# Graph network: 384 of 784 edge tiles sorted on chip instead of 352, and 50 rounds with gathers instead of 54

## The diff under test

One constant is larger by 32 tiles:

```diff
-SORTED = 352
+SORTED = 384
 GROUP = 8
 ROUNDS = (E // TE + 1 - SORTED + GROUP - 1) // GROUP
```

## The computation

```python
dst = jnp.minimum((3125 * jax.random.uniform(..., (100000,)) ** 2.0).astype(jnp.int32), 49999)
_o = jnp.argsort(dst, stable=True)      # the edges come sorted by dst; src is uniform
...
m_in = jnp.concatenate([h[src], h[dst], edge_attr], axis=1)
msg = jax.nn.relu(m_in @ msg_w1 + msg_b1) @ msg_w2 + msg_b2
agg = jax.ops.segment_sum(msg, dst, num_segments=h.shape[0])
```

## Where the time went without the edit

| | before |
|---|---|
| time, median of 3 runs (lowest, highest) | 3470.83 us (3460.67, 3476.32) |
| time of the profiled execution | 3476.77 us |
| its span | 3475.0 us |
| TensorE matmul (PE) busy | 3133.7 us, 90% |
| VectorE (DVE) busy | 1663.7 us, 48% |
| ScalarE (ACT) busy | 1252.4 us, 36% |
| GpSimd (POOL) busy | 913.8 us, 26% |
| PE busy from 2800 to 2900 us (edge phase) | 88.16 us of 100, granted clock 0.98 |
| POOL busy in the same stretch | 72.92 us of 100 |
| DMA indirect gathers (L2653), 432 | 2696.6 to 3374.0 us |
| loads of sorted groups (L2600), 60 | 2723.5 to 3437.8 us |

### Its profile

One profiled execution on the slowest core, in us unless ns is written; L12 is line 12 of the kernel. 1 busy time (PEld: TensorE's weight loads), 2 busy tenths in 40 slices (PEclk: granted clock), 3 DMA queues, 4 the chain that ended last, 5 costly groups with the idle time before them and its releaser, 6 DMA issues. The chain is left out here.

```text
span 3475.0 us, 84739 instructions
## 1 busy us (share of the span) xinstructions
PE 3133.7 (90%) x24546; PEld 2442.5 (70%) x24547; DVE 1663.7 (48%) x4537; ACT 1252.4 (36%) x3809; POOL 913.8 (26%) x938
## 2 busy tenths in 40 slices
PE   5988999998989889999789999999999588888888
PEld 3656666676765444444369999999987488888877
DVE  7977777888984540000344311111133455555544
ACT  6766776777760240000243322211233111111111
POOL 2000000000011000000137777500012767676650
PEclk8999999999999999999789999999999799999999
DMA  3012222333348649779325433222242544444442
GB/s 87 10 46 67 67 73 85 110 110 111 110 134 200 161 100 232 187 186 234 82 50 126 119 80 78 75 81 73 79 119 64 120 109 107 103 105 101 97 95 67
DMA packets 115781, 368.35 MB, mean 106 GB/s; under 512 B 37613, under 2 KB 54481, under 8 KB 102712
## 3 DMA queue, kind: packets, MB, share of 16 engines
q1 hardware_dynamic: 86647, 334.12, 35.0%
q0 software_dynamic: 25696, 29.21, 5.7%
q10 hardware_dynamic: 3154, 1.60, 0.2%
HBM read 278.22 MB, written 86.61 MB: 105 GB/s over the span
## 5 line engine op out<-in xcount | busy, mean ns | idle before, releaser
L2653 POOL DMA_INDIRECT edge_rows<-src_table,src_idx x432 | 476.7, 1103 | 202.1 <-issue 125.0
L2295 POOL DMA_INDIRECT slots<-lane,src_idx x352 | 343.3, 975 | 107.7 <-issue 107.7
L1422 PE MATMUL prop_ps<-rows,y 125*128 125x500 f32 (+1 forms) x798 | 306.7, 543 | 16.2 <-DMA rows<-adj_rows 9.4
L781 ACT ACTIVATE build_place<-build_place,w 128x128 f32<-128x128 bf16 x690 | 265.0, 402 | 142.7 <-DVE build_place L725 101.4
L2844 PE MATMUL edge_ps<-edge_work 128*128 128x125 f32 x2128 | 280.5, 287 | 36.6 <-DVE m_agg_t L2703 36.6
L851 PE MATMUL build_ps<-build_place 128*128 128x325 bf16 (+1 forms) x1380 | 298.4, 298 | 1.7 <-ACT build_place L781 0.6
L2844 PEld LDWEIGHTS edge_ps<-edge_work 128*128 128x128 f32 x2128 | 260.9, 200 | 44.1 <-issue 40.2
L1422 PEld LDWEIGHTS prop_ps<-rows,y 125*128 125x128 f32 x798 | 143.5, 191 | 177.4 <-issue 153.3
L843 PE MATMUL build_ps<-build_place 128*128 128x325 bf16 (+1 forms) x690 | 207.2, 300 | 66.3 <-DVE build_place L727 30.5
L725 DVE TENSOR_SCALAR build_place<-key_id,lane,one_w 128x128 f32<-128x128 f16 x690 | 237.2, 344 | 57.2 <-issue 28.9
L1081 POOL IOTA dst_raw<- 128x352 f32 x1 | 0.4, 430 | 996.3 <-POOLq L100 996.3
(11 more groups left out here) (466 smaller groups left out, 6251.9 us busy)
## 6 DMA issues: line engine op xcount, KB each, us to landing
rows<-adj_rows SPq DMA_DIRECT2D x62, 1367.2 KB
cnt_panels<-build_cnt SPq DMA_DIRECT2D x50, 683.6 KB
adj_rows<-rows SPq DMA_DIRECT2D x25, 1367.2 KB
n<-cnt_panels SPq DMA_DIRECT2D x40, 683.6 KB
orders_panel<-cnt_panels SPq DMA_DIRECT2D x40, 683.6 KB
edge_src_row<-slot_lanes SPq DMA_DIRECT2D x60, 250.0 KB
edge_dst_row<-slot_dst SPq DMA_DIRECT2D x60, 250.0 KB
h<-cnt_panels SPq DMA_DIRECT2D x20, 683.6 KB
```

The lines of the kernel that those rows point to most:

```text
L781: a.activation(places[s].wide(r, Places.SCALED), places[s].narrow(r, Places.LANES, 1), ACT.Copy, scale=g.w12[:, bass.ds(t, 1)]).then_inc(s ...
L1422: last = pe.matmul(ps[:, c, 0:n * B], (y[0:B] if h else g.h)[:, row, 0:D], rows[slot][:, b0 * B:(b0 + n) * B], start=at == 0, stop=at == N ...
L2295: pool.indirect_dma_start(dr.slots, bass.IndirectOffsetOnAxis(ap=g.src_idx[:, j:j + 1], axis=0), g.pay[:, j, :], None).then_inc(s_scattere ...
L2653: pool.indirect_dma_start(rows[:, r % AHEAD, i, :], None, dr.table, bass.IndirectOffsetOnAxis(ap=g.src_idx[:, t:t + 1], axis=0)).then_inc( ...
```

## Measured

New time over old: 1.0024, so close to no change.

With 384 tiles sorted the kernel takes 3480.87 us (median of 42 runs, 3466.61 to 3493.28), before it 3472.06 us (42 runs). The ratio is 1.0024, 95% interval 1.0014 to 1.0034: slower by 8.4 us, 3.5 us either way. The profiled execution has a span of 3483.6 us, before 3475.0 us.

The account below looks back on a forecast made before the run. TensorE was taken to set the edge phase's pace, rounds its end. Four removed rounds take 46 us off, returning wide rounds add 59 or 71, net +13 or +25: forecast 3486 us, range 3464 to 3504.

Parts of the forecast that it names:

- Fewer gathers buy nothing by themselves: Edge phase: TensorE sets the pace, 88.16 us busy of 100, GpSimd does not; number and length of rounds set the end.
- Padding gives back what the four removed rounds save: Edge phase: four rounds with gathers go, 46 us off; wide rounds coming back through padding add 59 or 71 us.
- The number of wide rounds, 8 or 9: End of the edge phase: 65 to 67 sorted groups, so 8 or 9 wide rounds instead of 3, each 11.8 us.
- some 160 edges: Sorted part's end: edges probably falling into destination block 6, opening up to 25 nearly empty tiles, 3 or 4 groups more.
- The price of a removed round, 11.4 us: Edge phase: a round with gathers, mean 12.7 us, less its share of block borders, is 11.4 us; four make 46 us.
- no border among them: Edge phase: the four rounds that go lie inside one dense destination block and hold no block border.
- Sort and scatter stay hidden: Ahead of the edge phase: scatter grows by 41 us but ends long before it; sort 9% wider on an idle VectorE.
- The size: Whole kernel: net +13 or +25 us, forecast 3486 us.

## Review

### Why the prediction was right or wrong

The forecast was 3486 us with 3464 to 3504 as range, with a chance of 0.47 for no change within 0.5% and of 0.48 for a slowdown beyond it. Measured were 3480.87 us, 0.24% slower than before. The main cause of this near-draw is that the rounds came out level: 57 before and 57 after, as the padding of the sorted part gave back what the removed gathers saved (a round with gathers works on one sorted and one gathered group, a wide round on two sorted ones), and the edge phase kept its length (753.6 us before, 754.1 and 749.9 after). The small slowdown that is left, 8.4 us, does not come from the rounds as far as these traces resolve (some 4 us), and its cause is open.

- **Fewer gathers buy nothing by themselves, TensorE and the rounds set the time: right.** GpSimd lost 37.7 us of work in the edge phase, and the phase took 754.1 us instead of 753.6, in a second trace 749.9. With 360 tiles, where one round of the 57 goes away, it took 741.2 us and the kernel 0.9981 of the time before; with 392 tiles, 58 rounds, it took 766.9 us and the kernel 1.0036.
- **Padding gives back what the four removed rounds save: right, and the main cause of the outcome.** The change took four gathered rounds and one border (a gathered group that touches two destination blocks) away, about 4 x 10.1 + 7 = 47 us, and put four wide rounds of 11.8 us in their place, 47 us. Of these, one wide round works on 16 edges: the sorted part ends 16 edges inside destination block 6, which opens 13 nearly empty tiles in 2 groups. With that round left out, and its 16 edges with it, the kernel took 3462.84 us, 0.9974 of the time before, and the edge phase 741.3 us.
- **The number of wide rounds, 8 or 9: one or two too many.** This is the step that failed. The forecast took the borders from the distribution, block 5 from edge 44,721 and block 6 from 48,990, so "some 160 edges" in block 6, 25 tiles, 3 or 4 groups. In the fixed input they lie at 44,863 and 49,136: 16 edges, 13 tiles, 2 groups. The sorted groups went from 59 to 64 and the wide rounds from 3 to 7; the trace has 64 passes of sorted groups.
- **The price of a removed round, 11.4 us, and no border among them: both off, and they cancelled.** The mean of 12.7 us was corrected by 3.7 us for each border, the busy time of TensorE in one pass. The rounds show 9.9 to 10.4 us as a rule without a border (10.6 to 12.1 in some, most of them near the start), and 6 to 9 us for a border, since it costs waits as well, and the clock in some cases (below). And one border did go: the forecast's own 48,990 lies ahead of 49,152, the end of the four groups that go, so by its own figures they could not be free of one. Four removed rounds at 11.4 are 46 us; four at about 10.1 and a border of about 7 are 47 us.
- **Sort and scatter stay hidden: supported, not closed.** With the edge phase cut out of both, 352 tiles took 2718.37 us and 384 tiles 2716.20 us, five runs each. In these two the last of the propagation's sums, behind the sort, started at 1289.0 us with 352 and at 1286.5 with 384. In the whole kernel with 384 the last scatter started at 2275.3 us, 427 us before the edge phase.
- **The size, +8.4 us: not explained, so the nearness of 3486 to 3480.87 is luck.** With the true counts the forecast's own prices give 47 us back for 46 saved, that is no change. The forecast got its 15 us from one or two wide rounds that do not exist, and the 8.4 us measured come from elsewhere: by the sum above the rounds make 0 us, by the edge phase's two traces +0.5 and -3.7 us. Nor does an excess show that grows with the sorted tiles. Beyond what the count of rounds gives, the times leave 3.5 us with 360 tiles, 2.8 with 384 less one wide round, and -1 with 392 (13 us by the rounds, 12.5 measured), each 5 to 6 us either way; the changed kernel, timed again in 12 runs, came to 1.0010 (0.9992 to 1.0028), 3.5 us, which agrees with 1.0024 and with no change. The first place to look is the propagation's later passes, which the constant does not size: from 1290 us to the first scatter they and the products behind them took 485.1 and 493.4 us in two traces with 352 tiles, 490.9 to 499.5 us in four with 384, 498.6 us with 360 and 502.3 us with 392. These are single traces, and those of 352 and 384 overlap, so what makes the 8.4 us, and how much of it is chance, stays open.

### What to carry to other kernels

Where work is rounded up to tiles, groups and rounds, count the rounds for the real data before moving a size by a step: here 352, 360, 384 and 392 tiles give 57, 56, 57 and 58 rounds, and the edge phase follows the rounds (753.6, 741.2, 754.1 and 766.9 us), not the size. Do not end such a region shortly behind a border of the data: 16 edges inside block 6 opened 2 groups, and 1,040 edges opened 4, because they fall into 25 tiles, one for each source block, that hold 3,200. And price a removed unit by the kind that goes (border or none), read from the timeline one by one, not by the mean of all of them. One round less of 57 is plain in the length of its phase in a trace (12.4 us shorter with 360 tiles, where two traces of one program differ by 4.2) and only just visible in the time of the kernel (6.6 us, 5.2 either way, in 12 runs).

### What the runs showed of the hardware

A border costs more than the work of its second pass. TensorE's timeline of the kernel with 384 tiles, where the sums of one gathered group go over two blocks:

```profile
3326.39 1.95 PE L2844 MATMUL edge_ps<-edge_work 128*128 128x125 f32 x16
3330.14 3.19 PE L2844 MATMUL edge_ps<-edge_work 128*128 128x125 f32 x16 [1.80 <-DVE m_agg_t L2703]
```

and VectorE's between them:

```profile
3328.53 1.26 DVE L2745 SCALAR_TENSOR_TENSOR edge_work<-dst,block_base,edge_lane_id 128x1000 f32<-128x1000 f32 x1 [4.36 <-PE edge_ps L2844]
3329.70 0.28 DVE L2703 TENSOR_TENSOR m_agg_t<-m_agg_t,edge_ps  x1
```

The second pass needs a new one-hot matrix (L2745) in the buffer that the first pass has just read, so VectorE starts only when TensorE is done, and TensorE waits 1.80 us for it and for the sum behind it (L2703). Then the same 16 matmuls take 3.19 us instead of 1.95. The windows of that stretch show it in their clock column (third from the end):

```profile
3314.00:3326.00 12.00, 10.50 (x125) 9.65 (x124) 5.79 (x8) 2.08 (x2) 8.80 (x8) 1.00 0.49 110
3326.00:3330.00 4.00, 2.34 (x23) 2.15 (x20) 1.45 (x2) 1.02 (x1) 3.08 (x4) 1.00 0.53 100
3330.00:3337.00 7.00, 6.86 (x48) 6.14 (x48) 2.71 (x4) 0.00 (x0) 2.67 (x3) 0.56 0.38 73
3337.00:3343.00 6.00, 5.66 (x58) 5.46 (x58) 3.68 (x5) 1.06 (x1) 0.00 (x0) 0.95 0.14 46
3379.00:3456.00 77.00, 68.05 (x732) 65.52 (x730) 35.83 (x52) 13.30 (x13) 0.00 (x0) 1.00 0.23 82
```

TensorE was busy 2.34 us of the four before, with the gap of 1.80 us in them, and then had a granted clock of 0.56 for 7 us, close to half, that is mostly the lower level of 1.2 instead of 2.4 GHz. The Trainium skill, page "TensorE: Matmul & The Clock Gate", section "What's actually happening", has two levels, half and full; the trace is in line with it, 0.56 here as a mean of 7 us, against 1.00 in the wide rounds of the last row, which have only gaps of 0.5 to 0.9 us.

The clock does not fall at every border. At the next one the gap and the busy time are nearly the same, and the clock stays (two rows of the timeline, then two of the windows):

```profile
3355.43 1.95 PE L2844 MATMUL edge_ps<-edge_work 128*128 128x125 f32 x16
3359.23 2.04 PE L2844 MATMUL edge_ps<-edge_work 128*128 128x125 f32 x16 [1.85 <-DVE m_agg_t L2703]
...
3355.00:3359.00 4.00, 2.38 (x24) 2.19 (x21) 1.43 (x2) 1.02 (x1) 0.00 (x0) 1.00 0.18 65
3359.00:3366.00 7.00, 6.18 (x65) 5.61 (x65) 4.84 (x8) 1.06 (x1) 0.00 (x0) 1.00 0.17 60
```

That is the difference between a round of 13.8 us and one of 16.6 us behind a border. The windows of the whole rounds, the round of 16.6 us first, then the two rounds of the next border, then one without a border:

```profile
3326.59:3343.16 16.57, 14.43 (x122) 13.32 (x121) 7.85 (x11) 2.08 (x3) 5.46 (x5) 0.79 0.34 71
3343.16:3355.63 12.47, 10.95 (x130) 10.13 (x129) 5.76 (x8) 2.08 (x2) 0.00 (x0) 1.00 0.18 63
3355.60:3369.40 13.80, 11.36 (x122) 10.59 (x122) 7.82 (x11) 2.08 (x2) 0.00 (x0) 1.00 0.16 57
3369.42:3379.45 10.03, 9.41 (x106) 8.77 (x105) 5.69 (x8) 2.08 (x2) 0.00 (x0) 1.00 0.27 101
```

The border of the middle two rows costs 12.47 + 13.80 - 2 x 10.03 = 6.2 us, of which 10.95 + 11.36 - 2 x 9.41 = 3.5 us are TensorE's work and 2.7 us waits. Where the clock falls, 1.6 to 2.8 us come on top. It fell behind 9 of 18 borders in the first trace of the kernel with 384 tiles and behind 8 of 18 in the second, and not behind the same ones; what decides it is not shown.
